# A transformer block on Trainium2: v's bias moved to the residual rows, v copied by ScalarE, one more step of lag for the weighing, and the rows of the maxima placed in front of the third step

## The chip, the cores and the metric

One Trainium2 chip with 8 cores. Every core runs the same program on its own share of 512 tokens (half of one of four sequences of 1024), and no core talks to another. The metric is the device time of the slowest core, in microseconds.

## The reference, cut to what matters

A pre-norm transformer block: 16 heads of width 8 over 1024 tokens, and a feed-forward part with two shared and eight routed experts.

```python
x = x + attn(layernorm(x))          # x: (4, 1024, 128)
x = x + ffn(layernorm(x))

# attn
xn = (x - mu) * rsqrt(var + 1e-5) * ln_g + ln_b
q, k, v = (xn @ Wq + bq), (xn @ Wk + bk), (xn @ Wv + bv)   # (B, T, 16, 8)
w = softmax(q k^T / sqrt(8))                               # over the keys, per head
y = w v                                                    # the rows of w sum to 1
# ffn: rmsnorm, two shared experts and the top 2 of 8, 128 -> 512 -> 128, exact gelu
```

## The kernel before, in words

The program is written by hand: each engine has its own list of instructions, and semaphores tie the lists together. Nothing is scheduled by a tool; what the code issues first is executed first on its engine.

**Start.** The tokens are normed twice, turned (`turn_x`), and projected to q, k and v (`project`, `project_v`, one for each half of the tokens). q and k are cut in three bfloat16 parts (`part0`, `remainder`, `part1`, `part2`). For the first three pairs of heads TensorE builds stacked rows from the parts (`build`, nine of them in `BUILD_ORDER`, in the banks `BUILD_BANKS`), and ScalarE keeps them in `qs` and `ks` (`keep_build`; the first keys are kept by VectorE). For the other five pairs DMAs do that. v goes to `vst`: VectorE adds its bias while it copies it out of PSUM (`take_v`, twice).

**Attention.** There are 16 units (2 groups of 256 queries by 8 pairs of heads), and 4 steps in each, `d` = 0 to 3. What follows runs as a pipeline:
- `scores(s)`, 8 steps ahead (`LEAD`): TensorE computes a piece of q k^T, and VectorE takes its maxima (`maxima`, L859) out of one of two slots of PSUM. When the four pieces of a unit are done, `whole_max` (L864) reduces them to the negative maximum of each query, and GpSimd cuts it in three parts (`split_max(u)`, four instructions, L556 to L559).
- `rows_of_max(u + 1)` (L1261, L1264): TensorE adds these parts to q's rows of the next unit, and ScalarE writes them back (`set_bias`, L691). This stands in unit u behind the third step's products and scores (`ROWS_AT` = 2).
- `shifted(u, d)` (L1229): TensorE computes k q^T less the maximum, in two banks of a ring of three (`EXP_BANKS`). `rows_of_max` takes an item of the same ring; `rows_item` and `exp_item` number the items, and `freed` makes each wait for the item three before it. ScalarE takes the exponentials (L724, two for each step).
- `weigh(m, c)` (L1249): TensorE multiplies the probabilities with v, 8 chunks for two units, `WEIGH_AT` steps behind. When a pair of units is complete, ScalarE copies the result out of its one bank (`copy_o`, L698), and the next pair's first `weigh` waits for the copy.

GpSimd also cuts the weights of the ten experts in high and low parts (`split_w`, 5 instructions for an expert, L539 to L547), so many behind each `split_max` as `W_OF_UNIT` says: 2, 3, 3, 3 in the first four units, 4 in each of the units 4 to 10. Until the first `weigh`, TensorE runs two spare matmuls in each step (`keep_warm`).

**Feed-forward part.** It begins when the last unit ends; its end is some 70 us later. The change does not touch it, except that the residual rows `x_res` hold something more.

The lines that a sentence can't say: how a unit's steps stand on TensorE, and on ScalarE.

```python
for d in range(STEPS):                       # TensorE, unit u
    s = STEPS * u + d
    shifted(u, d)
    if s + LEAD <= LAST_STEP: scores(s + LEAD)
    if d == ROWS_AT and u < UNITS - 1: rows_of_max(u + 1)
    for i in range(weighed(s), weighed(s + 1)): weigh(*divmod(i, TILES))
```

Of the kernel before, what the change touches and what calls it, by code (L numbers as in the profile page):

```python
# [24 lines left out]
ALU = mybir.AluOpType  # L25
# [31 lines left out]
WEIGH_AT = STEPS + 1  # L57
# [30 lines left out]
BUILD_ORDER = ((0, 0), (0, 1), (1, 0), (0, 2), (1, 1), (1, 2), (2, 0), (2, 1), (2, 2))  # L88
BUILD_BANKS = (7, 3, 7, 4, 5, 7, 4, 5, 7)
FIRST_KEYS = BUILD_ORDER.index((0, 1))  # L90

BUILD_BEHIND = {1: 2, 2: 1, 3: 2, 4: 1, 5: 1}
# [7 lines left out]
WARM_FIRST, WARM_TURNED, WARM_STACKS, WARM_STEP = 14, 2, 2, 2  # L100
# [57 lines left out]
def rows_item(u):  # L158
    return 0 if u == 0 else CHUNKS * (u - 1) + 2 * ROWS_AT + 2 + u


def exp_item(m):
    u, j = divmod(m, CHUNKS)
    return m + 1 + u + (1 if j > 2 * ROWS_AT + 1 and u + 1 < UNITS else 0)
# [38 lines left out]
def transformer_block(nc, x, consts, picks, w1, w2, out):  # L203
    with ExitStack() as ctx:
# [104 lines left out]

        build_bank = lambda j: bank[BUILD_BANKS[j]]  # L310
        up_ps, y_ps = bank[0:4], bank[4:7]
# [9 lines left out]
        second_ready = sem("second_ready")  # L321
        first_keys_kept = sem("first_keys_kept")
# [166 lines left out]
        def _(pool):  # L489
# [28 lines left out]
            G.memset(vst[:, :, :, DH:DH + 1], 1.0).then_inc(vst_padded, 1)  # L518

# [106 lines left out]
        def _(act):  # L626
# [41 lines left out]
            part1(0)  # L668
            part1(1)
            A(loaded[:, 1:2], zeros[:, 0:1], ACT.Exp)  # L670
# [11 lines left out]

            keep_build(0)
            part1(2)
            for n in range(FIRST_KEYS + 1, BUILT * BUILDS):
                keep_build(n)

# [72 lines left out]
        def _(dve):  # L760
# [78 lines left out]
            def take_v(i):  # L839
                dve.wait_ge(v_full, i + 1)  # L840
                shape = [P, TILES // 2, H, DH]
                V.tensor_tensor(vst[:, 4 * i:4 * i + 4, :, 0:DH], bank[5 + i][:, :].rearrange("p (t h d) -> p t h d", h=H, d=DH),
                                matrix("bv").rearrange("p (h d) -> p h d", d=DH).unsqueeze(1).to_broadcast(shape),
                                ALU.add).then_inc(v_ready, 1)

            remainder(0)
            remainder(1)
            ln_weights(1)
# [31 lines left out]
            def norms2(g, part):  # L880
# [6 lines left out]
                if part == 0:  # L887
                    dve.wait_ge(norm_done, (1, len(TURNS))[g])
                    V.tensor_tensor(x_res[:, ts, :], x_res[:, ts, :], y_all[:, ts, :], ALU.add).then_inc(x1_done, 1)
                    return  # L890
# [120 lines left out]
            for s in range(STEPS * UNITS):  # L1011
                maxima(s)
                if s == 1:
                    take_v(0)
                if s % STEPS == STEPS - 1:
                    whole_max(s // STEPS)
                if s == STEPS - 1:
                    take_v(1)
# [98 lines left out]
        def _(pe):  # L1117
# [24 lines left out]
            def project_v(i):  # L1142
                for t in range(4):
                    at = (4 * i + t) * P
                    last = mm(bank[5 + i][:, t * P:(t + 1) * P], xnT[:, at:at + P], matrix("wv"), start=True, stop=True)
# [8 lines left out]
            project_v(0)  # L1154
# [4 lines left out]
            project_v(1)  # L1159

            def build(n):
# [11 lines left out]
                elif BUILD_BANKS[n] == 5:  # L1173
                    pe.wait_ge(v_ready, 1)
# [6 lines left out]
            keep_warm(WARM_STACKS, bank[1])  # L1181
            for n in range(FIRST_KEYS + 1):
                build(n)

# [134 lines left out]
            for s in range(LEAD - 1):  # L1319
                scores(s)  # L1320
                for _ in range(BUILD_BEHIND.get(s, 0)):
                    build(n)
                    n += 1
            pe.wait_ge(v_ready, 2)
            rows_of_max(0)

            pe.wait_ge(built, kept(BUILT * BUILDS - 1))
            for u in range(UNITS):
                for d in range(STEPS):
                    s = STEPS * u + d  # L1330
                    shifted(u, d)
                    if s == 0:
                        scores(LEAD - 1)
                    if s + LEAD <= LAST_STEP:
                        scores(s + LEAD)
                    if d == ROWS_AT and u < UNITS - 1:
                        rows_of_max(u + 1)
# [6 lines left out]
                    if s < WEIGH_AT:  # L1344
# [111 lines left out]
```

## Time and profile before

| | us |
|---|---|
| median of two runs (183.16 to 183.35) | 183.26 |
| the profiled execution's own time | 183.46 |
| its span, slowest core | 181.6 |
| spans of its eight cores | 179.7 to 181.6 |
| TensorE busy, share of the span | 167.3 (92%) |
| VectorE / ScalarE / GpSimd busy | 151.4 / 142.2 / 88.1 |

The time is that of the slowest core, so 1.86 us of it lie around the span. A busy time is an average over stages with different limits; what one stage is limited by is read from its own stretch of the trace.

### The profile page before, as it was taken

The page shows a single profiled execution, that of the slowest core. Times are in us where ns is not written, and L with a number is a line of the kernel's source. Part 1 is how long each engine was busy: PE and PEld are TensorE (multiplying, and loading weights), DVE is VectorE, ACT ScalarE, POOL GpSimd, SP SyncE. Part 2 cuts the span into 40 slices and gives each one's busy share as a digit, 9 for nine tenths or more (in the row PEclk, how much of TensorE's full clock was granted, in tenths as well). Part 3 has the DMA queues.
Part 4 walks back from the last instruction along what each step waited for, and adds up shares of the span by engine and source line. Part 5 has one row for each costly group of instructions (what it writes and reads, how often), then busy time and mean ns, then how long its engine had stood idle before and what let it go on. Part 6 is the DMA issues. An engine that isn't in the chain of part 4 may idle for free.

```text
span 181.6 us, 4299 instructions; the slowest of 8 cores (179.7 to 181.6 us)
## 1 busy us (share of the span) xinstructions
PE 167.3 (92%) x1475; PEld 97.1 (53%) x1475; DVE 151.4 (83%) x289; ACT 142.2 (78%) x308; POOL 88.1 (49%) x192
## 2 busy tenths in 40 slices
PE   5787698999999999999899989999999999999991
PEld 2354222333333333343233344699998888889980
DVE  6767699999999999989999617289987996598993
ACT  4556546999999999969899984999759798958850
POOL 7400513877788888883346885011054320065420
PEclk9999999999999999999999996999999999999999
DMA  4893252336980000000000000034000002500000
GB/s 109 215 311 97 83 158 69 96 107 189 283 283 3 4 0 0 4 0 5 0 0 5 0 4 2 0 97 140 0 4 2 0 0 54 184 0 0 4 31 31
DMA packets 8958, 11.67 MB, mean 64 GB/s; under 512 B 712, under 2 KB 5288, under 8 KB 8936
## 3 DMA queue, kind: packets, MB, share of 16 engines
q1 hardware_dynamic: 8936, 11.39, 21.4%
q8 instruction: 12, 0.20, 0.4%
q14 instruction: 10, 0.08, 0.1%
HBM read 9.63 MB, written 1.75 MB: 63 GB/s over the span
## 4 chain that ended last, share of the span: by engine, by line
PE 63%; DVE 16%; ACT 8%; issue 7%; DMA 2%; POOL 1%; POOLq 0%; DVEq 0%; ACTq 0%
PE bank L1249 17%; PE bank L1229 9%; PE slot L1201 5%; DVE halfmax L859 5%; ACT probs L724 5%; PE slot L1308 4%; PE bank L1365 4%; PE slot L1316 4%; PE slot L1315 4%; PE bank L1368 3%; PE bank L1367 3%; DMA x_res<-x 2%; DVE hid_low L1037 2%; PE bank L1261 2%; PE slot L1277 1%
## 5 line engine op out<-in xcount | busy, mean ns | idle before, releaser
L724 ACT ACTIVATE probs<-bank 128x512 f32<-128x512 f32 x128 | 69.5, 598 | 10.3 <-PE bank L1229 7.0
L859 DVE TENSOR_REDUCE halfmax<-slot 128x2 f32<-128x1024 f32 x64 | 75.1, 1218 | 2.2 <-PE slot L1201 1.9
L1037 DVE TENSOR_TENSOR hid_low<-hid,hid_high 128x256 fp32r<-128x256 f32 (+1 forms) x68 | 36.9, 568 | 10.1 <-ACT hid_high L748 9.4
L1249 PE MATMUL bank<-probs,vst 128*32 128x256 f32 x512 | 40.3, 397 | 1.1 <-ACT o_sb L698 1.0
L743 ACT ACTIVATE hid<-slot,given 128x256 f32<-128x256 f32 (+1 forms) x68 | 31.8, 511 | 6.2 <-PE slot L1316 6.2
L1229 PE MATMUL bank<-qs,ks 64*128 64x256 bf16 x256 | 27.4, 275 | 1.2 <-ACT qs L691 0.6
L1201 PE MATMUL slot<-ks,qs 64*128 64x512 bf16 x128 | 25.3, 378 | 2.8 <-DVE halfmax L859 1.7
L611 POOL TENSOR_TENSOR acc<-acc,gated 128x256 f32<-128x256 f32 (+1 forms) x11 | 11.1, 1005 | 28.4 <-DVE gated L1061 28.4
L1229 PEld LDWEIGHTS bank<-qs,ks 64*128 64x128 bf16 x256 | 8.7, 94 | 27.2 <-ACT probs L724 19.0
L748 ACT CAST hid_high<-hid 128x256 fp32r<-128x256 f32 (+1 forms) x55 | 23.2, 456 | 0.0
L1365 PE MATMUL bank<-hid_high,w_high 128*128 128x256 f32 (+1 forms) x68 | 21.2, 312 | 0.5 <-DVE hid_low L1037 0.5
L1308 PE MATMUL slot<-rT_high,w_high 128*128 128x256 f32 (+1 forms) x68 | 21.2, 311 | 0.0
L1368 PE MATMUL bank<-hid_high,w_low 128*128 128x256 f32 (+1 forms) x68 | 20.5, 302 | 0.0
L1367 PE MATMUL bank<-hid_low,w_high 128*128 128x256 f32 (+1 forms) x68 | 20.5, 302 | 0.0
L1316 PE MATMUL slot<-rT_high,w_low 128*128 128x256 f32 (+1 forms) x68 | 20.5, 301 | 0.0
L1315 PE MATMUL slot<-rT_low,w_high 128*128 128x256 f32 (+1 forms) x68 | 20.4, 301 | 0.0
L1249 PEld LDWEIGHTS bank<-probs,vst 128*32 128x32 f32 x512 | 11.1, 109 | 17.2 <-ACT probs L724 9.0
L617 POOL TENSOR_SCALAR hid_high<-hid 128x256 fp32r<-128x256 f32 x13 | 6.6, 509 | 17.7 <-ACT hid L743 17.6
L1365 PEld LDWEIGHTS bank<-hid_high,w_high 128*128 128x128 f32 x68 | 12.8, 189 | 1.8 <-DVE hid_low L1037 1.2
L1308 PEld LDWEIGHTS slot<-rT_high,w_high 128*128 128x128 f32 x68 | 12.8, 189 | 1.5 <-ACT hid L743 0.7
L543 POOL TENSOR_TENSOR w_low<-w_raw,w_high 128x512 fp32r<-128x512 f32 x10 | 12.7, 1273 | 1.2
L547 POOL TENSOR_TENSOR w_low<-w_raw,w_high 128x512 fp32r<-128x512 f32 x10 | 12.7, 1272 | 1.2
(169 smaller groups left out, 242.9 us busy)
## 6 DMA issues: line engine op xcount, KB each, us to landing
w_raw<-w SPq DMA_DIRECT2D x20, 256.0 KB, 6.9
gate_in<-gates_scr SPq DMA_DIRECT2D x2, 640.0 KB, 5.6
ks<-k_scr SPq DMA_DIRECT2D x10, 96.0 KB
gate_in<-gates_scr SPq DMA_DIRECT2D x2, 384.0 KB, 5.9
x_res<-x SPq DMA_DIRECT2D x2, 256.0 KB, 4.0
k_scr<-k_parts SPq DMA_DIRECT2D x1, 480.0 KB, 3.6
qs<-q_scr SPq DMA_DIRECT2D x10, 48.0 KB
k_scr<-k_parts SPq DMA_DIRECT2D x1, 320.0 KB, 4.3
```

What stands on the lines that cost most here:

```text
L724: held(A(probs[:, u % PROBS_RING, 2 * d + a, :], exp_bank(m), ACT.Exp, scale=SCALE), s2_full, m + 1).then_inc(exp_done, 1)
L743: held(A(hid[:, n % 2, k, 0:size], up_ps[k][:, 0:size], ACT.Gelu, bias=column("b1", e * HCH + k)), up_full, HCH * n + k + 1).then_inc(gelu ...
L859: held(V.tensor_reduce(halfmax[:, u % 2, :, tile, half], max_slot[max_item(s) % SLOTS][:, :, :], AX.X, ALU.max), s1_full, 2 * (s + 1)).the ...
L1037: ins = V.tensor_tensor(hid_low[:, n % 2, k, 0:size], hid[:, n % 2, k, 0:size], hid_high[:, n % 2, k, 0:size].bitcast(F32), ALU.subtract)
L1201: ins = mm(max_slot[max_item(s) % SLOTS][:, a, :], qs[rows, p, at:at + P], ks[rows, p, half * HALF:(half + 1) * HALF], start=True, stop=True)
L1229: ins = mm(exp_bank(m)[:, i * QUERIES:(i + 1) * QUERIES], ks[rows, p, c * P:(c + 1) * P], qs[rows, p, g * QUERIES:(g + 1) * QUERIES], star ...
L1249: last = mm(o_ps[VCOLS * h:VCOLS * (h + 1), 0:QUERIES], vst[:, c, head, :], probs[:, u % PROBS_RING, c // 2 * 2 + a, at], start=(c == 0), ...
L1308: ins = mm(up_ps[k][:, 0:size], high, rT_high[:, cs], start=True, stop=False)
L1315: mm(up_ps[k][:, 0:size], high, rT_low[:, cs], start=False, stop=False)
L1316: mm(up_ps[k][:, 0:size], low, rT_high[:, cs], start=False, stop=True).then_inc(up_full, 1)
L1365: held(mm(result, high, hid_high[:, n % 2, k, 0:size], start=(k == 0), stop=False), low_done, HCH * n + k + 1)
L1367: mm(result, high, hid_low[:, n % 2, k, 0:size], start=False, stop=False)
```

## The change

Six things are changed together.
1. v's bias no longer goes into v. Since the rows of the softmax sum to 1, it can be added to the result: GpSimd adds `bv` once to the own half of the residual rows `x_res` (128x512), behind its memsets of the start. VectorE waits for that where it adds the attention's result.
2. `take_v` is now a plain copy by ScalarE, between the `keep_build`s. VectorE's two instructions are gone.
3. The order of the start: `project_v(0)` stands behind the second build and `project_v(1)` behind the third `scores`, in banks 5 and 6; the second half's `ln_weights` stands in front of `remainder(1)`; two spare matmuls are gone; ScalarE loads the table of the exponential one instruction earlier.
4. The builds have another order and other banks, and the last one stands in the first step of the first unit, in front of `scores(7)`.
5. `WEIGH_AT` goes from 5 to 6: each `weigh` and each `copy_o` comes one step later. The spare matmuls run in steps 1 to 5 instead of 0 to 4.
6. `rows_of_max(u + 1)` stands in front of the third step's `shifted` instead of behind its `scores`; `set_bias(u + 1)` follows the exponentials of the second step (and `copy_o`, where there is one), and the ring's numbering moves by two items.

The number of matmuls for the result is the same.

```diff
-WEIGH_AT = STEPS + 1
+WEIGH_AT = STEPS + 2
+COPY_AT = (WEIGH_AT + 2 * STEPS - 1) % STEPS
-BUILD_ORDER = ((0, 0), (0, 1), (1, 0), (0, 2), (1, 1), (1, 2), (2, 0), (2, 1), (2, 2))
+BUILD_ORDER = ((0, 0), (0, 1), (0, 2), (1, 0), (1, 1), (1, 2), (2, 0), (2, 1), (2, 2))
...
 def rows_item(u):
-    return 0 if u == 0 else CHUNKS * (u - 1) + 2 * ROWS_AT + 2 + u
+    return 0 if u == 0 else CHUNKS * (u - 1) + 2 * ROWS_AT + u
...
+            own = x_res[:, 0:OWN, :]
+            G.tensor_tensor(own, own, matrix("bv").unsqueeze(1).to_broadcast([P, OWN, D]), ALU.add).then_inc(bv_added, 1)
...
+            def take_v(i):
+                act.wait_ge(v_full, i + 1)
+                nc.scalar.copy(vst[:, 4 * i:4 * i + 4, :, 0:DH], v_bank[i][:, :].rearrange("p (t h d) -> p t h d", h=H, d=DH)
+                               ).then_inc(v_ready, 1)
...
-                    if d == 0 and u % 2 == 1 and 1 < u < UNITS - 1:
+                    if (u, d) == (0, 0):
+                        keep_build(BUILT * BUILDS - 1)
+                    if d == COPY_AT and u % 2 == 1 and 1 < u < UNITS - 1:
                         copy_o(u // 2 - 1)
-                    elif d == ROWS_AT and u + 1 < UNITS:
+                    if d == ROWS_AT - 1 and u + 1 < UNITS:
                         set_bias(u + 1)
...
             remainder(0)
+            ln_weights(1)
             remainder(1)
-            ln_weights(1)
...
-                if s == 1:
-                    take_v(0)
...
+                    if d == ROWS_AT and u < UNITS - 1:
+                        rows_of_max(u + 1)
                     shifted(u, d)
                     if s == 0:
+                        build(BUILT * BUILDS - 1)
                         scores(LEAD - 1)
                     if s + LEAD <= LAST_STEP:
                         scores(s + LEAD)
-                    if d == ROWS_AT and u < UNITS - 1:
-                        rows_of_max(u + 1)
```

TensorE in the middle of the attention, the second, third and fourth step of a unit; L1261 and L1264 are the rows of the maxima, L1229 `shifted`, L1201 `scores`, L1249 `weigh`. Before:

```order
L1229 MATMUL bank<-qs,ks 128x256 x4
L1201 MATMUL slot<-ks,qs 128x512 x2
L1249 MATMUL bank<-probs,vst 32x256 x4
L1229 MATMUL bank<-qs,ks 128x256 x4
L1201 MATMUL slot<-ks,qs 128x512 x2
L1261 MATMUL bank<-qs,identb 128x256
L1264 MATMUL bank<-identb,mparts 128x128 x2
L1249 MATMUL bank<-probs,vst 32x256 x4
L1229 MATMUL bank<-qs,ks 128x256 x4
L1201 MATMUL slot<-ks,qs 128x512 x2
```

The same place now, where L1269 and L1272 are the rows of the maxima, L1237 `shifted`, L1209 `scores` and L1257 `weigh`:

```order
L1237 MATMUL bank<-qs,ks 128x256 x4
L1209 MATMUL slot<-ks,qs 128x512 x2
L1257 MATMUL bank<-probs,vst 32x256 x4
L1269 MATMUL bank<-qs,identb 128x256
L1272 MATMUL bank<-identb,mparts 128x128 x2
L1237 MATMUL bank<-qs,ks 128x256 x4
L1209 MATMUL slot<-ks,qs 128x512 x2
L1257 MATMUL bank<-probs,vst 32x256 x4
L1237 MATMUL bank<-qs,ks 128x256 x4
L1209 MATMUL slot<-ks,qs 128x512 x2
```

The three matmuls of the rows went ahead of one `shifted` and one `scores`.

ScalarE over two units; L724 (now L744) are the exponentials, L698 (L718) `copy_o`, L691 (L711) `set_bias`. Before:

```order
L724 ACTIVATE probs<-bank 128x512 x4
L698 COPY o_sb<-bank 128x256
L724 ACTIVATE probs<-bank 128x512 x4
L691 CAST qs<-bank 128x256
L724 ACTIVATE probs<-bank 128x512 x8
L691 CAST qs<-bank 128x256
```

Now:

```order
L744 ACTIVATE probs<-bank 128x512 x8
L718 COPY o_sb<-bank 128x256
L711 CAST qs<-bank 128x256
L744 ACTIVATE probs<-bank 128x512 x8
L711 CAST qs<-bank 128x256
```

The copy moved behind two more exponentials and now stands right in front of `set_bias`.

## Rows read from the trace of the kernel before

**Rows 1.** The page: its head, and the chain that ended last.
```profile
span 181.6 us, 4299 instructions; the slowest of 8 cores (179.7 to 181.6 us)
...
PE 63%; DVE 16%; ACT 8%; issue 7%; DMA 2%; POOL 1%; POOLq 0%; DVEq 0%; ACTq 0%
```

**Rows 2.** Timeline of PE: start, us, line, what, count [idle before].
```profile
55.22 0.64 PE L1249 MATMUL bank<-probs,vst 128*32 128x256 f32 x8
...
56.61 0.64 PE L1249 MATMUL bank<-probs,vst 128*32 128x256 f32 x8 [0.20 <-ACT o_sb L698]
57.18 0.39 PE L1229 MATMUL bank<-qs,ks 64*128 64x256 bf16 x4
57.41 0.38 PE L1201 MATMUL slot<-ks,qs 64*128 64x512 bf16 x2
57.72 0.28 PE L1261 MATMUL bank<-qs,identb 128*128 128x256 bf16 x1
...
58.04 0.64 PE L1249 MATMUL bank<-probs,vst 128*32 128x256 f32 x8
58.61 0.52 PE L1229 MATMUL bank<-qs,ks 64*128 64x256 bf16 x4
...
59.28 0.64 PE L1249 MATMUL bank<-probs,vst 128*32 128x256 f32 x8
...
60.39 0.64 PE L1249 MATMUL bank<-probs,vst 128*32 128x256 f32 x8
```

**Rows 3.** Timeline of DVE: the last maxima of a unit, and its whole maximum.
```profile
59.38 1.23 DVE L859 TENSOR_REDUCE halfmax<-slot 128x2 f32<-128x1024 f32 x1 [0.31 <-PE slot L1201]
60.65 0.16 DVE L864 TENSOR_REDUCE negmax<-halfmax 128x4 f32<-128x8 f32 x1
```

**Rows 4.** Timelines of DVE and POOL: the whole maximum of unit 4, its first part.
```profile
45.50 0.16 DVE L864 TENSOR_REDUCE negmax<-halfmax 128x4 f32<-128x8 f32 x1
...
45.74 0.21 POOL L556 TENSOR_TENSOR mparts<-negmax,zeros 128x4 bf16<-128x4 f32 x1 [0.81 <-DVE negmax L864]
```

**Rows 5.** Timelines of POOL and PE: first and last part of unit 10, its rows.
```profile
76.59 0.21 POOL L556 TENSOR_TENSOR mparts<-negmax,zeros 128x4 bf16<-128x4 f32 x1
...
77.45 0.22 POOL L559 TENSOR_TENSOR mparts<-mrest,mparts 128x4 bf16<-128x4 f32 x1
...
77.84 0.28 PE L1261 MATMUL bank<-qs,identb 128*128 128x256 bf16 x1
```

**Rows 6.** All waits of POOL from 46 to 81 us: total, times, longest.
```profile
POOL w_high L545 <- POOL w_low L543: 0.8, 5, 0.2
POOL w_raw L541 <- POOL w_high L539: 0.7, 4, 0.2
POOL w_high L539 <- POOL w_low L547: 0.5, 3, 0.2
```

**Rows 7.** Timelines of PE and DVE in the start, up to unit 1's maximum.
```profile
19.98 0.61 PE L1201 MATMUL slot<-ks,qs 64*128 64x512 bf16 x4 [1.04 <-DVE ks L852]
20.42 2.36 DVE L859 TENSOR_REDUCE halfmax<-slot 128x2 f32<-128x1024 f32 x2 [0.70 <-PE slot L1201]
22.70 0.68 DVE L842 TENSOR_TENSOR vst<-bank,given 128x512 f32<-128x512 f32 x1
...
26.67 4.63 DVE L859 TENSOR_REDUCE halfmax<-slot 128x2 f32<-128x1024 f32 x4
31.33 0.16 DVE L864 TENSOR_REDUCE negmax<-halfmax 128x4 f32<-128x8 f32 x1
```

**Rows 8.** Timeline of ACT in the last units: the routing rows, then `set_bias(15)`.
```profile
104.90 0.37 ACT L705 COPY rT<-slot 128x256 f32<-128x256 f32 x1 [0.44 <-PE slot L1286]
...
106.63 0.37 ACT L691 CAST qs<-bank 128x256 bf16<-128x256 f32 x1
```

**Rows 9.** Timeline of PE: the same sixteen matmuls at two clocks.
```profile
105.39 1.07 PE L1249 MATMUL bank<-probs,vst 128*32 128x256 f32 x16
...
109.52 1.93 PE L1249 MATMUL bank<-probs,vst 128*32 128x256 f32 x16
```

More of the change, by code:

```diff
@@ L84 @@
 BUILDS = 3
-BUILD_ORDER = ((0, 0), (0, 1), (1, 0), (0, 2), (1, 1), (1, 2), (2, 0), (2, 1), (2, 2))
-BUILD_BANKS = (7, 3, 7, 4, 5, 7, 4, 5, 7)
+BUILD_ORDER = ((0, 0), (0, 1), (0, 2), (1, 0), (1, 1), (1, 2), (2, 0), (2, 1), (2, 2))
+BUILD_BANKS = (7, 3, 4, 7, 4, 7, 4, 7, 7)
 FIRST_KEYS = BUILD_ORDER.index((0, 1))
-BUILD_BEHIND = {1: 2, 2: 1, 3: 2, 4: 1, 5: 1}
+V_BEHIND = 2
+BUILD_BEHIND = {1: 2, 2: 1, 3: 2, 4: 1}
 FILLED = 6
@@ L158, in rows_item @@
 def rows_item(u):
-    return 0 if u == 0 else CHUNKS * (u - 1) + 2 * ROWS_AT + 2 + u
+    return 0 if u == 0 else CHUNKS * (u - 1) + 2 * ROWS_AT + u
 def exp_item(m):
     u, j = divmod(m, CHUNKS)
-    return m + 1 + u + (1 if j > 2 * ROWS_AT + 1 and u + 1 < UNITS else 0)
+    return m + 1 + u + (1 if j >= 2 * ROWS_AT and u + 1 < UNITS else 0)
 ROWS_BY_ITEM = {rows_item(u): u for u in range(UNITS)}
@@ L310, in transformer_block @@
         build_bank = lambda j: bank[BUILD_BANKS[j]]
+        v_bank = (bank[5], bank[6])
         up_ps, y_ps = bank[0:4], bank[4:7]
@@ L321, in transformer_block @@
         second_ready = sem("second_ready")
+        bv_added = sem("bv_added")
         first_keys_kept = sem("first_keys_kept")
@@ L518, in _ @@
             G.memset(vst[:, :, :, DH:DH + 1], 1.0).then_inc(vst_padded, 1)
+            pool.wait_ge(xn_dve, 1)
+            pool.wait_ge(xn_act, 1)
+            pool.wait_ge(consts_in, 16)
+            own = x_res[:, 0:OWN, :]
+            G.tensor_tensor(own, own, matrix("bv").unsqueeze(1).to_broadcast([P, OWN, D]), ALU.add).then_inc(bv_added, 1)
             def clear_later():
@@ L668, in _ @@
             part1(0)
+            A(loaded[:, 1:2], zeros[:, 0:1], ACT.Exp)
             part1(1)
-            A(loaded[:, 1:2], zeros[:, 0:1], ACT.Exp)
             part0(2)
@@ L681, in keep_build @@
                     A(ks[:, p, (i - 1) * HALF:i * HALF], src, ACT.Identity, bias=column("fill")).then_inc(built, 1)
+            def take_v(i):
+                act.wait_ge(v_full, i + 1)
+                nc.scalar.copy(vst[:, 4 * i:4 * i + 4, :, 0:DH], v_bank[i][:, :].rearrange("p (t h d) -> p t h d", h=H, d=DH)
+                               ).then_inc(v_ready, 1)
             keep_build(0)
             part1(2)
-            for n in range(FIRST_KEYS + 1, BUILT * BUILDS):
+            take_v(0)
+            for n in range(FIRST_KEYS + 1, BUILT * BUILDS - 1):
                 keep_build(n)
+                if n == V_BEHIND:
+                    take_v(1)
             def set_bias(u):
@@ L837, in part2 @@
                 V.tensor_tensor(at(2), rest[:, n, :], at(1), ALU.subtract).then_inc(parts_ready, 1)
[L839 to L844, printed above, removed]
             remainder(0)
+            ln_weights(1)
             remainder(1)
-            ln_weights(1)
             part2(0)
@@ L1144, in project_v @@
                     at = (4 * i + t) * P
-                    last = mm(bank[5 + i][:, t * P:(t + 1) * P], xnT[:, at:at + P], matrix("wv"), start=True, stop=True)
+                    last = mm(v_bank[i][:, t * P:(t + 1) * P], xnT[:, at:at + P], matrix("wv"), start=True, stop=True)
                 last.then_inc(v_full, 1)
@@ L1179, in build @@
                 last.then_inc(build_full, 1)
-            keep_warm(WARM_STACKS, bank[1])
             for n in range(FIRST_KEYS + 1):
                 build(n)
+            project_v(0)
             def scores(s):
@@ L1320, in _ @@
                 scores(s)
+                if s == V_BEHIND:
+                    project_v(1)
                 for _ in range(BUILD_BEHIND.get(s, 0)):
@@ L1343, in _ @@
                             weigh(*divmod(i, TILES))
-                    if s < WEIGH_AT:
+                    if 0 < s < WEIGH_AT:
+                        if s == 1:
+                            pe.wait_ge(built, kept(BUILT * BUILDS - 1))
                         keep_warm(WARM_STEP, o_ps)
```

12 lines of the change are left out of this document (3 added, 9 removed).

## The prediction

> **What bounds the kernel now.** I read the page first, then the timelines of the engines in the attention, then the waits of GpSimd. The page [rows 1] gives the span and says that the chain that ended last runs for 63% through TensorE and for 16% through VectorE. The attention lies between about 29 and 110 us, so what matters is the length of one of its 16 units, and which engine sets it.
>
> TensorE has a fixed step: from one `weigh` to the next 60.39 - 59.28 = 1.11 us [rows 2]. The rows of the maxima cost 58.04 - 57.72 = 0.32 more. A unit of four steps without any wait is thus 4 x 1.11 + 0.32 = 4.76 us. Two stalls come on top. The `shifted` behind the rows takes 0.52 instead of 0.39, because its second bank is freed by an exponential that ends just then: 0.13 in each unit. And the first `weigh` of a pair of units waits for `copy_o`: 56.61 - 55.22 = 1.39 instead of 1.11, or 0.28 in every second unit. Two units come to 2 x (4.76 + 0.13) + 0.28 = 10.06, 5.03 for one.
>
> VectorE needs four maxima and a short reduction: (31.33 - 26.67) + 0.08 = 4.74 us for a unit [rows 7]. It is a little faster than TensorE, and waits 0.31 for the scores in some units [rows 3].
>
> GpSimd is the one that the page hides, with its low busy share. In the units 4 to 9 it cuts four pieces of the weights behind each `split_max`. The parts of unit 4 begin at 45.74 [rows 4], those of unit 10 at 76.59 [rows 5]: 30.85 us for six units, or 5.14 for one, more than the 5.03 of TensorE. And in the whole stretch from 46 to 81 us GpSimd never waits for a maximum, only for itself, 2.0 us in all [rows 6]. So here GpSimd is full and is the slowest of the four. That shows in the rows of unit 10: the last part ends at 77.45 + 0.22 = 77.67, and TensorE begins the rows at 77.84, 0.17 later [rows 5]. The reserve that TensorE had is used up there, by chance just before GpSimd's load ends.
>
> **The change part by part.** The sum is made against the profiled execution, 183.46 with a span of 181.6, 0.20 above the median of 183.26.
>
> *The copy.* `weigh` and `copy_o` both move by one step, so the copy still stands right behind the exponentials of the step before. But that step is now the third, and TensorE does the rows first, 0.32 us. That covers the 0.28. There are seven such copies, at most 7 x 0.28 = 2.0 us if nothing else is late; at least nothing, where something else is. The exponential's stall of 0.13 stays: the rows still stand between two `shifted`, and the second of them still needs the exponential of the step just before.
>
> *The rows, moved.* They now stand in front of one `shifted` and one `scores`, and so are wanted 57.72 - 57.18 = 0.54 us earlier [rows 2]. This makes a loop that decides the speed. From the rows of one unit to those of the next: rows 0.32, `shifted` and `scores` 0.54, `weigh` 0.57 (58.61 - 58.04), `shifted` 0.23 (57.41 - 57.18) and then the fourth `scores`; from its start to VectorE's maximum 0.44 (20.42 - 19.98 in [rows 7]); from there to the end of the whole maximum 60.65 + 0.16 - 59.38 = 1.43 [rows 3]; to GpSimd 0.08 [rows 4]; its four parts 1.08 (77.67 - 76.59, [rows 5]); to TensorE 0.1 to 0.17, I take 0.13. That is 4.82, and 4.87 with the few hundredths by which VectorE is still busy with the piece before. Before the change the same loop had 0.54 less, since the fourth `scores` is only one `weigh` behind the rows. So:
> - where GpSimd has time (units 1 to 3), a unit takes 4.87 instead of VectorE's 4.74;
> - where GpSimd is full (units 4 to 9), it takes what GpSimd takes, 30.85 for the six at least. The units are not alike, since each leaves out another of the five cuts, and a short one can't be done faster than the loop; I add 0.3 (an estimate, between 0 and 0.5): 31.15.
>
> *The start.* VectorE loses two instructions of 0.68 [rows 7]. The second half of the tokens is scaled before `remainder(1)`, and TensorE has neither v nor the two spare matmuls in front of the builds, so I get the first scores at 18.8 instead of 19.98. But ScalarE now has two copies of about the same 0.68 (the same data out of PSUM; no row shows ScalarE doing just this) among the `keep_build`s, on which the scores of unit 1 wait: I follow its maxima from 26.67 to 25.95, 0.7 earlier. Then comes the last build, 0.65, in front of `scores(7)`, which the last of these four maxima needs, so the whole maximum of unit 1 comes at about 31.1 instead of 31.33: 0.2 gained, between 0.7 and nothing. GpSimd's add of the bias is one instruction of about 1.2 us at 22 us; GpSimd then waits until 25 or so for the first whole maximum, which hides it. Without that cover it would cost at most its length, once.
>
> *Put together.* The parts of unit 1 begin 0.2 earlier, at about 31.35. Three units later: 31.35 + 3 x 4.87 = 45.96, which is 0.2 **later** than the 45.74 of before. Parts of unit 10: 45.96 + 31.15 = 77.11; rows 1.08 + 0.13 later, 78.32, and 0.54 more of work has still to be done at that point than before: 78.32 + 0.54 - 77.84 = 1.0 behind. From there on GpSimd has less to do. Where VectorE norms the first group (81 to 88 us) the moved rows cost up to 0.5 again; against that stand one or two copies that no longer hold anything, 0.28 each: I take zero for the two.
>
> *The end of the attention.* `set_bias(15)` now stands in front of ScalarE's copy of the routing rows (104.90) instead of behind the next exponentials (106.63) [rows 8]. TensorE issues its rows behind the matmuls that the routing copy waits for, so ScalarE waits 0.3 to 0.9 and gets back nothing of it: I take 0.3.
>
> The sum: 1.0 + 0 + 0.3 = 1.3 us. The feed-forward part has no change in it and passes this on. 183.26 + 1.3 = **184.6**. With the bounds of the start (-0.5 to +0.2), the uneven units (-0.3 to +0.2), the middle (-0.3 to +0.5) and the end (0 to +0.6), mostly apart, this case by itself holds 183.7 to 185.7.
>
> **The rivals.**
> *Faster: TensorE's stalls were the bound.* If GpSimd's parts come in time after all, the copies give up to 7 x 0.28 = 2.0, of which I count 1.7, and the start 0.2 to 0.9: 183.26 - 2.1 = 181.2. For it: the stall is plain in the rows, seven times over, and VectorE is relieved. Against it: 5.14 for GpSimd's unit, which nothing in the change lowers. Chance 0.15.
> *No difference.* The start gives 0.9 and it survives, because the units 1 to 3 keep VectorE's 4.74; unit 4's parts then begin at 45.0, and the sum is 1.3 - 0.9 - 0.3 = 0.1: 183.4. For it: my path through the start is worked out over many steps. Chance 0.2.
> *Much slower: the clock.* TensorE runs at 2.4 GHz nearly everywhere, but in this trace sixteen matmuls took 1.07 at 105 us and 1.93 at 110 us, at 1.2 GHz [rows 9], after waits for ScalarE. The change adds waits of TensorE for GpSimd of up to 0.5 us in several units, and gaps where v's matmuls were. If the clock falls twice in the attention, each time for some two steps' worth of such matmuls and what lies beside them, that is 2 x 0.9, on top of 1.3: 186.4. Against it: the wait of 1.04 at 19.98 [rows 7] was not followed by any slower matmul. It decides only if the granted clock falls before 60 us. Chance 0.07.
> The Trainium skill, TensorE: Matmul & The Clock Gate, section "HAM oscillation", says that idle gaps of TensorE bring back the lower clock, and that this can repeat in a loop; by that rule this rival would be the outcome, by the row at 19.98 it is not, for gaps as short as these.
> *The forecast case* has the rest, 0.58.
>
> **How the numbers follow.** The likeliest case gives 184.6. Below it the case of no difference belongs in the range, above it half of the clock's: 182.6 to 186.2 leaves out the fast case (0.15) and the rest of the clock's. Two per cent, 3.7 us, is about what a measurement of this kernel can tell from no change. No case reaches 3.7 us on the fast side, and only the clock's upper end on the slow side: faster 0.02, within 0.94, slower 0.04.
>
> **What would show each step.** In the profile after: the wait of the rows' matmul for GpSimd's last part, 0.2 to 0.6 us in the units 5, 7, 9 and 10; no wait of `weigh` for the copy; parts of unit 4 at about 46.0 and of unit 10 at about 77.1; first scores near 18.8; ScalarE's `set_bias` of the last unit ahead of the routing copy with a wait in front. If the rows never wait for GpSimd, or unit 10's parts begin before 76.6, the forecast is wrong, and the time is below 183.

## The result, and the profile after

The changed kernel takes 184.55 us (183.29 to 185.34), against 183.19 (183.03 to 183.75) for the kernel before beside it: a ratio of 1.0055, 95% interval 1.0039 to 1.0071. It is 0.55% slower, well within the 2% that the forecast called no change; 184.6 was forecast. The two medians lie 1.36 us apart, the ratio stands for 1.0 us: the times of the changed kernel come in two heaps, at 183.3 to 183.8 and at 184.2 to 185.3, and its median falls into the upper one. The profiled execution took 183.61 with a span of 182.1. Ratios and counts of executions leave out those few in which half of the chip ran at a clearly lower clock.

Stages are compared on cores that nothing disturbed. In the kernel before, the rows shown ahead of the prediction are of core 2, which got its tokens 0.39 us late and ran slowly for a while near 110 us (span 181.6); core 6 had neither (179.7). After, core 6 is one of four that got their tokens in time, at 181.4 to 181.6. So "before" below is its core 6, and the rows of before read 0.39 more until 107 us.

First the waits: GpSimd from 46 to 81 us, then TensorE from 30 to 110 us, both of core 6 after, answering [rows 6].

```profile
POOL mparts L567 <- DVE negmax L879: 0.9, 1, 0.9
POOL w_high L556 <- POOL w_low L554: 0.7, 4, 0.2
POOL w_raw L552 <- POOL w_high L550: 0.7, 4, 0.2
...
PE bank L1269 <- POOL mparts L570: 2.2, 5, 0.5
PE slot L1209 <- DVE halfmax L874: 1.5, 3, 0.9
PE bank L1269 <- ACT probs L744: 0.9, 2, 0.5
```

The same view of TensorE before, core 6:

```profile
PE bank L1249 <- ACT o_sb L698: 1.0, 5, 0.2
PE slot L1201 <- DVE halfmax L859: 0.7, 3, 0.3
PE bank L1229 <- ACT probs L724: 0.4, 1, 0.4
```

The wait of `weigh` for the copy (L1249) is gone, and in its place the rows of the maxima (L1269) wait for GpSimd's last part (L570): a wait removed and a wait made. The page of the slowest core says the same in one line, against 63% for PE and 1% for POOL in [rows 1]:

```profile
PE 44%; POOL 18%; DVE 15%; issue 10%; ACT 8%; DMA 2%; DVEq 0%; POOLq 0%; ACTq 0%
```

TensorE around a unit's rows, core 6 after, answering [rows 2]. The rows stand ahead of L1237 and L1209, `weigh` keeps its step of 1.11 us, and the stall of the first `weigh` of a pair has gone:

```profile
56.52 0.64 PE L1257 MATMUL bank<-probs,vst 128*32 128x256 f32 x8
57.19 0.27 PE L1269 MATMUL bank<-qs,identb 128*128 128x256 bf16 x1
57.30 0.27 PE L1272 MATMUL bank<-identb,mparts 128*128 128x128 bf16 x2
57.51 0.43 PE L1237 MATMUL bank<-qs,ks 64*128 64x256 bf16 x4
57.74 0.42 PE L1209 MATMUL slot<-ks,qs 64*128 64x512 bf16 x2
58.08 0.64 PE L1257 MATMUL bank<-probs,vst 128*32 128x256 f32 x8
```

Unit 10, where GpSimd's load ends, answering [rows 5]: its last part ends at 77.92, TensorE takes it 0.15 later.

```profile
76.84 0.21 POOL L567 TENSOR_TENSOR mparts<-negmax,zeros 128x4 bf16<-128x4 f32 x1
...
77.70 0.22 POOL L570 TENSOR_TENSOR mparts<-mrest,mparts 128x4 bf16<-128x4 f32 x1
...
78.07 0.27 PE L1269 MATMUL bank<-qs,identb 128*128 128x256 bf16 x1 [0.49 <-POOL mparts L570]
```

That distance, 0.14 or 0.15 us, stands in 14 of the 16 units (not in 0 and 11); before, in the same 14, it ran from 0.20 to 0.84. In 14 units GpSimd's last part is the last thing that the rows wait for.

The start, VectorE of core 6 after, answering [rows 7]:

```profile
18.88 2.35 DVE L874 TENSOR_REDUCE halfmax<-slot 128x2 f32<-128x1024 f32 x2 [0.70 <-PE slot L1209]
...
25.63 3.49 DVE L874 TENSOR_REDUCE halfmax<-slot 128x2 f32<-128x1024 f32 x3 [0.70 <-PE slot L1209]
29.73 1.23 DVE L874 TENSOR_REDUCE halfmax<-slot 128x2 f32<-128x1024 f32 x1 [0.60 <-PE slot L1209]
30.99 0.16 DVE L879 TENSOR_REDUCE negmax<-halfmax 128x4 f32<-128x8 f32 x1
```

Before, the same core began unit 1's maxima at 26.28 and its whole maximum at 30.94:

```profile
26.28 4.62 DVE L859 TENSOR_REDUCE halfmax<-slot 128x2 f32<-128x1024 f32 x4
30.94 0.16 DVE L864 TENSOR_REDUCE negmax<-halfmax 128x4 f32<-128x8 f32 x1
```

The maxima begin 0.65 earlier, and the fourth waits 0.60 for `scores(7)`, which stands behind the last build. Nothing is left of the gain.

ScalarE at the end of the attention, core 6 after, answering [rows 8]: `set_bias(15)` (L711) stands ahead of the routing rows (L725), 0.82 of waiting in front of it.

```profile
105.96 0.37 ACT L711 CAST qs<-bank 128x256 bf16<-128x256 f32 x1 [0.82 <-PE bank L1272]
106.23 0.38 ACT L725 COPY rT<-slot 128x256 f32<-128x256 f32 x1
```

The first gelu of the feed-forward part, where all that the attention lost or won is passed on, after and before (core 6 of each): 1.25 us later.

```profile
116.33 0.47 ACT L765 ACTIVATE hid<-slot,given 128x256 f32<-128x256 f32 x1
```
```profile
115.08 0.47 ACT L743 ACTIVATE hid<-slot,given 128x256 f32<-128x256 f32 x1
```

### The profile page after: what moved, and what is told of

Its sections match the earlier page's. It is cut to its first block, busy times and chain, and to the rows that moved or that the text cites. A ratio compares the mean times of both kernels' runs of the same rounds, so it can differ in the third digit from the quotient of the medians.

```text
span 182.1 us, 4316 instructions; the slowest of 8 cores (181.4 to 182.1 us)
## 1 busy us (share of the span) xinstructions
PE 164.4 (90%) x1473; PEld 95.5 (52%) x1473; DVE 150.1 (82%) x287; ACT 143.8 (79%) x310; POOL 89.0 (49%) x193
## 4 chain that ended last, share of the span: by engine, by line
PE 44%; POOL 18%; DVE 15%; issue 10%; ACT 8%; DMA 2%; DVEq 0%; POOLq 0%; ACTq 0%
PE bank L1257 8%; DVE halfmax L874 5%; PE bank L1237 4%; PE slot L1316 4%; PE bank L1377 4%; PE slot L1324 4%; PE slot L1323 4%; POOL w_low L558 4%; POOL w_low L554 3%; PE bank L1380 3%; PE bank L1379 3%; PE slot L1209 3%; DMA x_res<-x 2%; DVE hid_low L1049 2%; POOL w_raw L552 2%
## 5 line engine op out<-in xcount | busy, mean ns | idle before, releaser
L744 ACT ACTIVATE probs<-bank 128x512 f32<-128x512 f32 x128 | 69.4, 598 | 4.9 <-PE bank L1237 3.8
L1257 PE MATMUL bank<-probs,vst 128*32 128x256 f32 x512 | 39.4, 390 | 0.1
L1237 PE MATMUL bank<-qs,ks 64*128 64x256 bf16 x256 | 26.3, 274 | 0.9 <-ACT qs L711 0.6
L1209 PE MATMUL slot<-ks,qs 64*128 64x512 bf16 x128 | 24.5, 378 | 2.2 <-DVE halfmax L874 1.7
L1257 PEld LDWEIGHTS bank<-probs,vst 128*32 128x32 f32 x512 | 10.8, 108 | 18.4 <-ACT probs L744 11.1
L1237 PEld LDWEIGHTS bank<-qs,ks 64*128 64x128 bf16 x256 | 8.2, 94 | 21.8 <-ACT probs L744 12.2
```

The costliest lines, as they stand in the source:

```text
L1209: ins = mm(max_slot[max_item(s) % SLOTS][:, a, :], qs[rows, p, at:at + P], ks[rows, p, half * HALF:(half + 1) * HALF], start=True, stop=True)
L1237: ins = mm(exp_bank(m)[:, i * QUERIES:(i + 1) * QUERIES], ks[rows, p, c * P:(c + 1) * P], qs[rows, p, g * QUERIES:(g + 1) * QUERIES], star ...
L1257: last = mm(o_ps[VCOLS * h:VCOLS * (h + 1), 0:QUERIES], vst[:, c, head, :], probs[:, u % PROBS_RING, c // 2 * 2 + a, at], start=(c == 0), ...
```

## The experiments

Every kernel is read in two ways: by its time, and by this first gelu on a core that nothing disturbed, called **the gelu** below. It leaves out what happens to single cores (last section), and two runs of the same code agree in it within 0.02 us. It comes from one traced execution of each kernel. A core is called late when its span is 1.2 us or more above the shortest that any core had with the same kernel.

### Which part costs: the rows, alone and undone

`rows_alone` is the kernel before with part 6; `rows_back` is the changed kernel without it. In both, `exp_item` and `set_bias` move with the rows, which these lines leave out.

```diff
-    return 0 if u == 0 else CHUNKS * (u - 1) + 2 * ROWS_AT + 2 + u
+    return 0 if u == 0 else CHUNKS * (u - 1) + 2 * ROWS_AT + u
...
+                    if d == ROWS_AT and u < UNITS - 1:
+                        rows_of_max(u + 1)
                     shifted(u, d)
...
-                    if d == ROWS_AT and u < UNITS - 1:
-                        rows_of_max(u + 1)
```

> The kernel before with only the rows of the maxima moved in front of the third step (ring and set_bias with them). Theory A: this part alone loses what the whole change lost and a little more, since the copy is not behind the rows: about 184.5; the rows begin 0.14 behind GpSimd's last part in every unit. Rival B: no change, 183.2.

> The changed kernel with the rows of the maxima back behind the third step's scores (and the ring's numbering and ScalarE's set_bias with them); everything else of the change stays. Theory A, the rows were moved into a loop through VectorE's last maximum and GpSimd's four parts: the loss goes, and what is left of the rest of the change shows. GpSimd is full in the units 4 to 9 and TensorE had only 0.17 us of reserve there, so the hidden copy can give little: about 182.8, no wait of the rows for GpSimd of more than 0.1 before unit 9. Rival B, the loss comes from the lag, from ScalarE's copies of v or from the new start: it stays at about 184.5.

Measured: `rows_alone` 184.59 us, ratio 1.007 (1.0056 to 1.0085), the gelu at 116.38; `rows_back` 183.20, ratio 0.9975 (0.995 to 1.0001), the gelu at 114.90. By the gelu the moved rows cost 1.3 us on the kernel before and 1.43 on the others' work, and by the ratios 0.7% and 0.8%: without them nothing of the loss is left.

### The lag alone

```diff
-WEIGH_AT = STEPS + 1
+WEIGH_AT = STEPS + 2
...
-                    if d == 0 and u % 2 == 1 and 1 < u < UNITS - 1:
+                    if d == 1 and u % 2 == 1 and 1 < u < UNITS - 1:
                         copy_o(u // 2 - 1)
```

> The kernel before with WEIGH_AT = 6 alone (and copy_o in the second step; two more spare matmuls in the sixth step). The wait of weigh for the copy, 0.28 in every second unit, goes in either theory. Theory A, GpSimd is full in the units 4 to 9: only what lies outside them is gained, about 182.9. Rival C, TensorE with its stalls is the bound: five to seven times 0.28, about 181.5.

Measured: 181.81 us, ratio 0.9919 (0.9903 to 0.9935), the fastest kernel of all, and faster than both that were compared. But the gelu comes at 114.76, only 0.32 earlier: of 1.5 us only a fifth is the copy's stall. So the time is near rival C's and the cause is not rival C's; what is left, 1.2 us by difference, is in single cores (last section). The time rests on six executions. Its waits, core 6 from 30 to 80 us, say why so little of 7 x 0.28 came out: the copy's wait is gone, and GpSimd's has come at once, at unit 10, whose rows begin at 77.44, against 77.45 before.

```profile
PE bank L1261 <- POOL mparts L559: 0.5, 1, 0.5
PE slot L1201 <- DVE halfmax L859: 0.2, 1, 0.2
```

### GpSimd's load

Two spreads of the same cuts: `light_after` and `light2_after` change the changed kernel, `light2_before` the kernel before, `lag_light2` and `lag_light2_again` (the same code twice) the kernel with the lag alone.

```diff
-        W_OF_UNIT = {0: 2, 1: 3, 2: 3, 3: 3, **{u: 4 for u in (*range(4, 11), 14)}, 15: 7}
+        W_OF_UNIT = {0: 2, **{u: 3 for u in range(1, 11)}, 11: 5, 12: 1, 13: 1, 14: 4, 15: 7}
```

That is the second spread; the first has 4 in unit 11 and 8 in unit 15.

> The changed kernel with GpSimd's cuts of the weights spread otherwise: 3 instead of 4 in each of the units 4 to 10, and 4, 1, 1, 4, 8 in the units 11 to 15 (the same 50 in all). Theory A: in units 4 to 9 the rows then wait for the loop only, 4.85 us for a unit instead of 5.17 (31.04 for six): 1.9 less, about 182.6 to 182.9. If the loop and GpSimd's load have nothing to do with it: 184.5. If the loop is there, but GpSimd's load isn't what fills it, less than 0.5 is gained.

> The changed kernel with this second spread of the cuts. In light_after a long cut of GpSimd, with both inputs in SBUF, lay over VectorE's two instructions that write r_tok, which then took 1.30 instead of 0.60 us and held up unit 15. Here the cuts in units 14 and 15 are the same as in the changed kernel: the two should take 0.6 again, and the feed-forward part begin 0.7 earlier than in light_after, at 114.5, where a core's clock stays up; time about 182.8. If the 1.30 had another cause, no change against light_after.

> The kernel before, with GpSimd's cuts of the weights spread anew: three pieces in each of the units 1 to 10, 5 in unit 11, 1, 1, 4 and 7 in the last four, in place of four in the units 4 to 10. WEIGH_AT is still 5 and the rows stand behind the scores, so the first product of a pair still waits for the copy. Theory (GpSimd's load hid the copy's stall): with GpSimd light, TensorE sets the unit, at 4.76 + 0.13 + half of 0.28 = 5.03 us, so the rows of unit 10 come at 47.4 + 6 x 5.03 = 77.6, no earlier than the 77.45 of before, the feed-forward part starts at 115.0 to 115.2 as before, and the time is within 0.2 us of it. The stall of 0.2 of the product for the copy stays in every second unit. Rival (GpSimd alone was the bound): the start comes 0.5 us or more earlier than 115.08, and the time falls below 182.8.

> The kernel before with WEIGH_AT = 6 and GpSimd's cuts of the weights spread otherwise (3 in each of the units 1 to 10, then 5, 1, 1, 4, 7). Theory A, GpSimd held lag_alone in the units 7 to 10: the rows of unit 10 begin about 0.9 earlier than in lag_alone (76.5 instead of 77.44), and the time falls by as much, to about 180.9. Rival: the copy's stall was all there was to gain, as lag_alone, 181.8.

> Part 5 of the change alone (one more step of lag, the rows behind the scores) with the same new spread of the cuts. It removes both the copy's stall and GpSimd's wait. Theory: the start of the feed-forward part at 114.5, 0.6 before the kernel before, and 0.3 before the run with the lag alone; a time of 181.3 to 182.0, ratio 0.990 to 0.994, so each of the two edits gives little by itself, and together they give more than their sum only if the spread alone gives nothing. Rival (the lag alone already has it all): the same time as the lag alone, ratio 0.992, and the spread adds nothing.

Measured: `light_after` 183.39 us, ratio 0.9989 (0.9967 to 1.0011); `light2_after` 183.03, 0.9967 (0.9926 to 1.0007); `light2_before` 185.33, 1.0107 (1.0077 to 1.0138); `lag_light2_again` 183.36, 0.9995 (0.997 to 1.002). `lag_light2` gave 1.0046 (1.0013 to 1.008), a ratio that rests on three executions, so only its trace is used; it agrees with its repetition within 0.02 us at the gelu. Three expectations of the time failed here: `light2_before` was to stay within 0.2 us and is 2.0 slower, the lag with the second spread was to take 181.3 to 182.0, and `light_after` 182.6 to 182.9. The gelus of the first two came as expected on the cores that nothing disturbed, that of `light_after` at 115.19; the last section shows what held them up.

The gelu of the six combinations, us, on an undisturbed core:

| | cuts as before | second spread |
|---|---|---|
| kernel before | 115.08 | 115.10 |
| lag alone | 114.76 | 114.48 |
| changed kernel | 116.33 | 114.72 |

The first row shows that GpSimd, which the prediction called the slowest of the four engines, was not the bound of the kernel before by itself. With three cuts a unit TensorE still waits for the copy, four times 0.2 in the stretch from 30 to 80 us of `light2_before`, core 5:

```profile
PE bank L1249 <- ACT o_sb L698: 0.8, 4, 0.2
```

and its rows of unit 10 begin where they did (77.45 before), six units of 5.03 us after those of unit 4:

```profile
77.43 0.28 PE L1261 MATMUL bank<-qs,identb 128*128 128x256 bf16 x1
```

Two limits of equal height stood beside each other: take the copy's away and GpSimd gives 0.32 back at most; take both and 0.60 come. The last row shows the loop of the moved rows. With GpSimd light, every unit of the changed kernel takes 4.89 us, and 1.6 us of delay are gone. So the loss needed both: rows wanted earlier, and a GpSimd that is never early.

### The start, and the end of the attention

`start_alone` has parts 1 to 4 only. `tail_after` is the changed kernel with ScalarE's copy of the routing rows ahead of the last `set_bias`.

```diff
+                    if STEPS * u + d == ROWS_STEP:
+                        take_rows(0)
                     if d == ROWS_AT - 1 and u + 1 < UNITS:
                         set_bias(u + 1)
...
-                    if STEPS * u + d == ROWS_STEP:
-                        take_rows(0)
-                    elif STEPS * u + d == SCORES_STEP:
+                    if STEPS * u + d == SCORES_STEP:
```

> Parts 1 to 4 of the change alone: v copied by ScalarE, the bias on the residual rows, the new order of the start; WEIGH_AT = 5 and the rows behind the third step's scores as before. If the start is worth the 0.2 us that the prediction gave it: 183.0. If, as the traces of the changed kernel and of rows_back suggest, the start gains nothing and the end of the program is 0.4 longer (last store 2.5 instead of 1.8 us to land, in all kernels that have these parts and in none that hasn't): 183.4 to 183.7, the feed-forward part starting within 0.1 of before on cores at full clock, and the same long last store.

> The changed kernel with ScalarE's copies of the routing rows (take_rows) in front of the last set_bias again, nothing else. The prediction's term for the end of the attention: 0.3 to 0.6 less, 184.1, and the feed-forward part 0.3 to 0.6 earlier. Rival: TensorE or the last unit's exponentials set that end anyway, no change, 184.5.

Measured: `start_alone` 183.72 us, ratio 1.0016 (1.0001 to 1.0031), the gelu at 115.13: the new order of the start gains nothing in the attention, and the 0.3 us by which the time rose are not there. `tail_after` 183.57, ratio 1.0011 (0.9976 to 1.0045), the gelu at 116.04, 0.29 earlier. The time fell by 1.0, more than the edit explains: fewer executions had a late core (5 of 11, against 16 of 28). From the rows of unit 15 to the gelu it takes 10.42 us, and 10.41 in the kernel before; the changed kernel takes 10.78. The routing rows no longer wait behind `set_bias`:

```profile
105.64 0.37 ACT L725 COPY rT<-slot 128x256 f32<-128x256 f32 x1 [0.44 <-PE slot L1294]
```

### The end of the program

The changed kernel ends its program 0.35 to 0.65 us later behind the last gelu than the kernel before, and every kernel with parts 1 to 4 does about the same. Parts 1 and 2 were built up one after the other: `bias_alone` has GpSimd's add of the bias and a plain copy by VectorE, `bias_copy` the copy by ScalarE too.

```diff
+            own = x_res[:, 0:OWN, :]
+            G.tensor_tensor(own, own, matrix("bv").unsqueeze(1).to_broadcast([P, OWN, D]), ALU.add).then_inc(bv_added, 1)
...
-                V.tensor_tensor(vst[:, 4 * i:4 * i + 4, :, 0:DH], bank[5 + i][:, :].rearrange("p (t h d) -> p t h d", h=H, d=DH),
-                                matrix("bv").rearrange("p (h d) -> p h d", d=DH).unsqueeze(1).to_broadcast(shape),
-                                ALU.add).then_inc(v_ready, 1)
+                V.tensor_copy(vst[:, 4 * i:4 * i + 4, :, 0:DH], bank[5 + i][:, :].rearrange("p (t h d) -> p t h d", h=H, d=DH)
+                              ).then_inc(v_ready, 1)
```

> Part 1 of the change alone: GpSimd adds v's bias to the residual rows in the start, and VectorE copies v out without it. It is to tell which part of the change lengthens the end of the program, where the last store's landing went from 1.9 us after its issue to 2.5 to 3.0, and VectorE's end came 0.35 us closer to the last gelu. Theory A (GpSimd's list, one instruction longer, does it): a landing of 2.5 us or more here too. Theory B (VectorE's and ScalarE's lists do it, from which two instructions went and to which two came): 1.9 us here. In both the start of the feed-forward part stays within 0.1 of 115.08, since the add lies where GpSimd waits for the first maximum.

> Parts 1 and 2 of the change: the bias on the residual rows, and v copied by ScalarE; the order of the start, the builds and their banks are those of before. Theory A (GpSimd's list): the last store lands 2.5 us or more after its issue, as in the run with part 1. Theory B (the lists of VectorE and ScalarE): 2.5 us or more here, 1.9 in the run with part 1. Theory C (the lists of TensorE, or the order of the start): 1.9 in both. The start of the feed-forward part: the 1.3 us that VectorE loses here come out in the maximum of unit 1 only if ScalarE's two copies do not hold up the builds; between 0.6 earlier than 115.08 and 0.7 later.

Measured, one execution of each: `bias_alone` 183.09 us, `bias_copy` 185.35 us (its slowest core was 1.8 us late at its first whole maximum, and its clock fell); the gelu at 115.07 and 115.14. The view of the DMA issues of the slowest core gives the transfer of the result: `bias_alone`, then `bias_copy`, microseconds to landing last.

```profile
out<-outs SPq DMA_DIRECT2D x2, 128.0 KB, 1.9
```
```profile
out<-outs SPq DMA_DIRECT2D x2, 128.0 KB, 2.7
```

Over the eight cores it is 1.9 to 2.1 and 2.4 to 2.7, against 1.8 to 2.0 in the kernel before and 2.3 to 2.6 in the changed one. VectorE's last instruction, on the other hand, comes sooner already with part 1: it waited 0.53 in the kernel before, and 0.17 in `bias_alone` and in the changed one (core 6 of before and after):

```profile
177.07 0.42 DVE L1114 TENSOR_TENSOR outs<-slot,outs 128x256 f32<-128x256 f32 x1 [0.53 <-DVE outs L1102]
```
```profile
177.98 0.42 DVE L1126 TENSOR_TENSOR outs<-slot,outs 128x256 f32<-128x256 f32 x1 [0.17 <-DVE outs L1114]
```

So theory A is out and theory B stands for the landing, as far as one execution of each can show: it is in the step where two instructions leave VectorE's list and two join ScalarE's, not in the order of the start. From last gelu to VectorE's end it is 5.22 without part 1 and 4.87 with it; from there to the end of the span 2.2 to 2.3 without part 2 and 2.9 to 3.4 with it, on all eight cores of each. Why lists that differ 150 us earlier do this stays open. The instruction queue moved 11 packets instead of 10 in the changed kernel, but it did so in `bias_alone` too, where the landing is short, so that does not explain the landing.

One more thing changes with part 1. The time is longer than the span of the slowest core, by 1.83 us in the kernel before (median of 22 executions) and by 1.81 to 1.85 in the kernels without part 1. With part 1 it is 1.52 in the changed kernel (28 executions) and 1.49 to 1.56 in the others. So 0.3 us of what the end of the program adds to the span is given back outside it; no trace shows where.

## Why the prediction held, and where it did not

| step | forecast | measured, core 6 |
|---|---|---|
| wait for the copy gone | yes | yes, 5 waits, 1.0 in all |
| maxima of unit 1 begin | -0.7 | -0.65 |
| whole maximum of unit 1 | -0.2 | +0.05 |
| a unit, 1 to 3 | 4.87 | 4.85 to 4.87 |
| parts of unit 4 | +0.2 | +0.45 (45.35 to 45.80) |
| units 4 to 9 | 31.15 | 31.04 |
| parts of unit 10 | +0.5 | +0.67 |
| rows of unit 10 begin | +0.5 | 77.45 to 78.07, +0.62 |
| rows of unit 10 to the gelu, less the routing rows | +0.54 | 38.26 - 37.63 - 0.36 = +0.27 |
| routing rows | 0.3 | 0.36 |
| start of the feed-forward part | +1.3 | +1.25 to +1.35 |
| behind the last gelu | 0 | +0.35 to +0.65 |
| around the span | 0 | -0.3 |

**What held.** Which engine was full was read from a wait that was absent: 2.0 us of waits of GpSimd, all for itself [rows 6]. Against a busy share of half it named the engine that would decide. The loop of 4.87 us, summed from nine rows, was right within 0.02, and so the loss through the units 1 to 3, where VectorE's 4.74 had set the pace, was priced before anyone had seen it. `rows_alone`, `rows_back` and the spread cuts then show each half of it: the rows are the loss, and GpSimd's load is what makes it one.

**What was off.** The start: the term "0.2 gained, between 0.7 and nothing" came out at its lower bound; ScalarE needed 0.58 for each copy of v, not 0.68, but the last build held the fourth maxima by 0.60. That 0.25 was paid back by smaller terms. The six uneven units cost 0.2 over GpSimd's old pace, not 0.3 (30.82 to 31.04 on core 6). And the 0.54 of "more work still to be done" at the rows of unit 10, the largest single term of the sum, did not come in full: from those rows to the gelu the changed kernel takes 0.63 more, of which 0.36 are the routing rows, so 0.27 is left for it and for the middle together. The rows of unit 15 show where: they begin 0.87 later, 0.25 more than those of unit 10, and behind them nothing of the 0.54 is seen, since `tail_after` takes the 10.42 of the kernel before. Core 6 before and after:

```profile
104.67 0.28 PE L1261 MATMUL bank<-qs,identb 128*128 128x256 bf16 x1
```
```profile
105.54 0.27 PE L1269 MATMUL bank<-qs,identb 128*128 128x256 bf16 x1
```

That the sum at the gelu came to 1.25 against 1.3 is thus partly luck: too much for this term, too little for the start. The stall of the exponential, said to stay at 0.13, is 0.04 in the units shown, since the rows now wait themselves.

**What was missed.** The feed-forward part was said to pass the 1.3 us on unchanged. It did, up to the last gelu; behind it 0.35 to 0.65 us came on top, so the best core's span went from 179.7 to 181.3 (medians), by 1.6. Against that stand the 0.3 us outside the span, which the forecast took as fixed, and the single cores. The kernel before had in each of 22 executions at least one late core, the changed one in 16 of 28; the slowest core's span rose by 1.35, so this took about 0.25 away. Added up, 1.25 + 0.4 - 0.3 - 0.25 = 1.1, and the medians of these executions, 183.42 and 184.49, lie 1.07 apart. The forecast had the clock as a danger only, and not as something that a lag of one step could take away. It had none of the last three terms, and they nearly cancelled: that part of the agreement is luck.

**The rivals.** "TensorE's stalls were the bound" fell: the stalls went and the rows waited 2.2 us for GpSimd. Yet its time of 181.2 is near what the lag alone reaches (181.81), for another reason. "No difference" asked for a gain at the start that did not survive. "The clock" did not come: the granted clock stays at full speed through the attention of all eight cores, in spite of five waits of TensorE for GpSimd of up to 0.49 us. The prediction cited the Trainium skill, TensorE: Matmul & The Clock Gate, section "HAM oscillation", as a rule by which this rival would be the outcome, and that reads too much into it. The kernel which the Trainium skill describes in that section computes for a shorter time than it then waits for a transfer, tile after tile. The waits here, 0.49 us at most in units of 4.85 to 5.39, are short beside the work between them, so the trace does not contradict it.

## What to carry to other kernels

Before moving work ahead on one engine, ask who produces what it waits for, and look for the waits that are missing: an engine that waits only for itself is full, whatever its busy share says. When a stall is plainly visible and removing it gives a fifth of its sum, look for a second limit just below, and try both edits together as well as apart. And take the parts of a change singly: here the one constant `WEIGH_AT` won 0.8% (ratio 0.9919, six executions); with parts 1 to 4 beside it, 0.25% was left (0.9975), and with the row placement it was a loss (1.0055). What parts 1 to 4 took is not in the attention, where the gelu moved by 0.1 only. In three of eleven executions `rows_back` had no late core and took 181.96 to 181.99, against 181.81 for the lag alone, so most of the distance is in how often a core was late.

## What the runs showed of the hardware

**VectorE and GpSimd shut each other out, and who starts first wins.** In `lag_light2_again` a cut of GpSimd begins within 0.02 us of VectorE's add of the attention's result (L889, both operands in on-chip memory). GpSimd's start stands 0.01 to 0.02 ahead on cores of either outcome, so which was first these rows do not tell. On core 0 VectorE got through: its add takes 0.42, GpSimd's cut 1.56 instead of 1.27.

```profile
82.08 0.42 DVE L889 TENSOR_TENSOR x_res<-x_res,y_all 128x256 f32<-128x256 f32 x1
```
```profile
82.07 1.56 POOL L543 TENSOR_TENSOR w_low<-w_raw,w_high 128x512 fp32r<-128x512 f32 x1
```

On core 7 of the same execution it is the other way round:

```profile
82.07 1.54 DVE L889 TENSOR_TENSOR x_res<-x_res,y_all 128x256 f32<-128x256 f32 x1
```
```profile
82.06 1.27 POOL L543 TENSOR_TENSOR w_low<-w_raw,w_high 128x512 fp32r<-128x512 f32 x1
```

That core then waits 1.11 us for its scores' slot, TensorE's granted clock falls to half in 88 to 90 us, and its span is 181.2 instead of 179.1. This is why the spread cuts, 0.6 us better on six cores, gave nothing in the time of the slowest. In `light2_before` the add took 1.54 or 1.55 on four of the eight cores (1, 2, 3 and 7), whose gelus came at 116.5 to 118.0 instead of 115.1: most of its 2.0 us are there.

Where the order shows, it decides. In `light2_after` VectorE's start stands 0.01 to 0.03 us ahead on seven cores, and on each its add takes 0.41 or 0.42 and the cut 1.52 or 1.53; core 7:

```profile
81.96 0.42 DVE L905 TENSOR_TENSOR x_res<-x_res,y_all 128x256 f32<-128x256 f32 x1
```
```profile
81.98 1.52 POOL L554 TENSOR_TENSOR w_low<-w_raw,w_high 128x512 fp32r<-128x512 f32 x1
```

In `light_after` GpSimd began 0.32 ahead, at another place: VectorE's two `r_tok` instructions took 1.30 instead of 0.60 beside a cut.

```profile
99.33 1.30 DVE L957 TENSOR_SCALAR r_tok<-x_res,roots,norm 128x128 f32<-128x128 f32 x2
```
```profile
99.01 1.27 POOL L558 TENSOR_TENSOR w_low<-w_raw,w_high 128x512 fp32r<-128x512 f32 x1
```

With the cut moved away, in `light2_after`, the two take 0.60 again, and the gelu comes at 114.72 instead of 115.19. The Trainium skill, SBUF — State Buffer, section "Who interferes with whom", states this rule: VectorE with two inputs from that memory and a GpSimd instruction that reads it exclude each other, as do VectorE in a mode of two ports and GpSimd, and "Issue order, not op shape, decides who blocks." The starts in `light2_after` and `light_after` agree with it.

**A wait near the end of the attention can cost twice.** TensorE of the kernel before waits 0.43 for an exponential at 107 us (core 6, first row) and is busy for 1.43 of the 2.00 us from 106 to 108 on cores 2 and 6 alike. On core 2 the clock then falls to 1.2 GHz (the fourth column of the other rows, in shares of 2.4 GHz):

```profile
107.38 0.39 PE L1229 MATMUL bank<-qs,ks 64*128 64x256 bf16 x3 [0.43 <-ACT probs L724]
```
```profile
106.00:108.00 2.00, 1.43 (x20) 1.00 0.00 0
108.00:110.00 2.00, 1.79 (x19) 0.86 0.01 4
110.00:112.00 2.00, 2.00 (x19) 0.50 0.00 0
```

On core 6 it does not, though TensorE is busy for the same 1.43 and 1.79 us there. The fall costs the core 1.4 to 1.6 us. Over 22 executions 40% of the cores of the kernel before ended 1.2 us or more above the best span; of the changed kernel it is 10%, of the lag alone 2% (one core of 48), where TensorE is busy for 1.87 of the same 2 us. `rows_alone` and `start_alone`, with the old lag, have 38% and 39%, and `rows_back`, with the new one, 11%. The two kernels with the collision above, `light2_before` (78%) and `lag_light2_again` (41%), stand apart. A core can also be late because its tokens came late: that, and not the clock, is the one late core of the lag alone, whose first whole maximum comes 1.95 us late. So the traces are counted too. A fall of the clock to half between 108 and 116 us shows on 16 of the 48 cores of the six kernels with the old lag, and on 3 of the 64 of the eight with the new one; the three had 1.81 to 1.87 of 2 us of work in front of it. It goes with `WEIGH_AT`, and the new lag makes it rare without ruling it out. That the 0.43 us of waiting are what brings it on is the likely reading; no run takes only that wait away. With eight cores and the slowest as the metric, 40% means nearly always. That the remaining 1.2 us of the 1.5 that the lag alone wins are this is worked out by difference.
